# Dividing PE's operand instead of the gradient in a sequential scan

**Profiler page.** How to read it: one execution, slowest core, us unless ns; L and a number is a source line. 1 busy time by engine, 2 the same in 40 slices (tenths; PEclk the granted TensorE clock), 3 DMA queues, 4 the chain that set the end, 5 groups by cost and what they waited for, 6 DMA issues and landing times. The chain is left out here.

```text
span 3308.3 us, 125892 instructions
## 1 busy us (share of the span) xinstructions
PE 2216.3 (67%) x49112; PEld 1590.9 (48%) x49112; DVE 2739.7 (83%) x10608; ACT 1333.5 (40%) x4829; POOL 1111.6 (34%) x1329
## 2 busy tenths in 40 slices
PE   0000000377767669998999899998989999746689
PEld 0000000244444456666666666666666666523379
DVE  8799999798888967777777777777777777689976
ACT  0300200145555434444444444444444444433455
POOL 0000000078888733333333333333333333244400
PEclk9555555699999955555555555555555555567789
DMA  4000000133333322222222222222222222233212
GB/s 161 0 0 0 0 0 0 54 123 134 133 130 130 132 54 45 43 44 42 44 45 43 42 44 45 43 45 42 44 43 44 43 43 44 59 106 110 68 62 100
DMA packets 379967, 197.06 MB, mean 60 GB/s; under 512 B 260016, under 2 KB 349368, under 8 KB 378296
## 3 DMA queue, kind: packets, MB, share of 16 engines
q1 hardware_dynamic: 369400, 189.38, 20.0%
q10 hardware_dynamic: 10048, 0.43, 0.2%
HBM read 98.14 MB, written 91.52 MB: 57 GB/s over the span
## 5 line engine op out<-in xcount | busy, mean ns | idle before, releaser
L1007 POOL TENSOR_TENSOR scan_pairs<-scan_raw_sb,scan_pair_mask 128x128 f32<-128x128 f32 x392 | 173.1, 463 | 1095.8 <-ACT scan_raw_sb L1046 1095.8
L1069 ACT ACTIVATE scan_sc_root<-scan_st 128x1 f32<-128x1 f32 x784 | 158.9, 203 | 670.6 <-DVE scan_st L1269 666.4
L1142 PE MATMUL scan_z_ps<-scan_grad,scan_pairs 32*32 32x32 f32 x6264 | 269.2, 246 | 139.0 <-DVE scan_grad L1288 136.3
L999 POOL TENSOR_SCALAR scan_kq_blocks<-scan_kq_compact,constants 128x256 f32<-128x256 f32 x392 | 356.4, 924 | 9.4 <-DMA scan_kq_compact<-dram_kq_features 9.2
L728 PE MATMUL ps_qk<-constants,proj_w_nat 128*128 128x128 f32 x8 | 2.2, 435 | 510.0 <-DMA proj_b_row<-in_ttt_b_dram 510.0
L1148 PE MATMUL scan_w_ps<-scan_grad,scan_k_rows 32*64 32x32 f32 x6264 | 341.9, 300 | 0.0
L1288 DVE SCALAR_TENSOR_TENSOR scan_grad<-scan_sc_zc,scan_sc_e,scan_sc_mq 128x32 f32<-128x32 f32 x784 | 212.1, 271 | 146.7 <-ACT scan_sc_mq L1075 145.8
L424 DVE SCALAR_TENSOR_TENSOR pool<-pool,limits 128x12768 f32<-128x12768 f32 (+2 forms) x24 | 322.1, 13422 | 12.5 <-ACT pool L409 11.7
L1142 PEld LDWEIGHTS scan_z_ps<-scan_grad,scan_pairs 32*32 32x32 f32 x6264 | 165.3, 136 | 296.3 <-DVE scan_grad L1288 293.4
L1130 PE MATMUL scan_z_ps<-scan_w_state,scan_kq_blocks 64*32 64x32 f32 x6272 | 253.0, 244 | 26.6 <-ACT scan_w_state L1058 12.4
L1075 ACT ACTIVATE scan_sc_mq<-scan_sc_m,scan_sc_rq 128x32 f32<-128x32 f32 x784 | 252.1, 322 | 33.5 <-DVE scan_sc_m L1279 11.8
(11 more groups left out here) (283 smaller groups left out, 5697.3 us busy)
## 6 DMA issues: line engine op xcount, KB each, us to landing
dram_scan_rows<-proj_row SPq DMA_DIRECT2D x98, 272.0 KB, 2.1
scan_rows<-dram_scan_rows SPq DMA_DIRECT2D x784, 34.0 KB, 2.0
dram_kq_features<-proj_kqT SPq DMA_DIRECT2D x98, 256.0 KB, 2.1
scan_kq_compact<-dram_kq_features SPq DMA_DIRECT2D x196, 128.0 KB, 2.3
image<-in_x_dram SPq DMA_DIRECT2D x8, 1568.0 KB, 19.6
dram_q_tokens<-proj_qk_rotated SPq DMA_DIRECT2D x98, 128.0 KB, 1.7
dram_scan_outputs<-scan_zbar SPq DMA_DIRECT2D x784, 16.0 KB, 1.6
fin_z<-dram_scan_outputs SPq DMA_DIRECT2D x14, 896.0 KB, 4.9
```

The lines of the kernel that those rows point to most:

```text
L999: nc.gpsimd.tensor_scalar(kqE[:, p, :, :, j // 2, j % 2, :], kqc[:, j // 2, :, p * CH:(p + 1) * CH, :], k.chan_head[:, j % 2:j % 2 + 1], N ...
L1142: last = nc.tensor.matmul(out[rows_of(r)], pairs[rows_of(r)], grads[rows_of(r)], start=False, stop=True)
```

**Starting point.**

- time, median of 3 (lowest, highest): 3311.73 us (3310.79, 3312.07)
- the profiled execution's own time: 3310.1 us
- its span: 3308.3 us
- PE / weight load / DVE / ACT / GpSimd busy: 67% / 48% / 83% / 40% / 34%
- granted TensorE clock, slices 11 to 33 of 40: mostly 0.5 of full speed
- steps of the scan: 784

**Task.**

```python
def _ln_l2_bwd(Z, tgt, g, b):
    D = Z.shape[-1]
    mu = Z.mean(-1, keepdims=True)
    var = ((Z - mu) ** 2).mean(-1, keepdims=True)
    std = jnp.sqrt(var + EPS_IN)
    xh = (Z - mu) / std
    gxh = (g * xh + b - tgt) * g
    return (D * gxh - gxh.sum(-1, keepdims=True) - xh * (gxh * xh).sum(-1, keepdims=True)) / (D * std)

def step(carry, inp):
    W1c, b1c = carry
    xq, xk, xv, et = inp
    Z1 = xk @ W1c + b1c
    grad = _ln_l2_bwd(Z1, xv - xk, g, bb)
    Attn1 = jnp.tril(xq @ xk.swapaxes(-1, -2))
    b1_bar = b1c - jnp.tril(et) @ grad
    Z1_bar = xq @ W1c - et * Attn1 @ grad + b1_bar
    last_eta = et[..., -1, :, None]
    W1n = W1c - (last_eta * xk).swapaxes(-1, -2) @ grad
    b1n = b1c - (last_eta * grad).sum(-2, keepdims=True)
    return ((W1n, b1n), xq + _ln(Z1_bar, g, bb, EPS_IN))
```

**Patch.** The gradient is formed from m and not from m divided by S, so it is S times what it was. ACT scales a copy of PE's other operand, the pairs and the key rows, by 1/S (`rq`) for each chunk, 128 columns in one instruction, and the rate of the bias sum by another. The dot product has the scale `rq` and takes the centred z (`zc`) from SBUF, where it took z from PSUM with the scale `r4`. ACT waits for pairs and key rows in PE's place, and the pairs and key rows lie in one tile.

```diff
--- before.py
+++ after.py
@@ -889,6 +889,7 @@
 
 
 
+
     with ExitStack() as ctx:
         def sb(name, shape):
             return ctx.enter_context(nc.sbuf_tensor("scan_" + name, shape, F32))
@@ -909,15 +910,16 @@
         kq_rows = sb("kq_compact", [P, 3 * PAST])
         kqc = kq_rows[:, 0:4 * RING].rearrange("p (a g m t) -> p a g m t", a=2, g=2, t=CS)
         kqE = sb("kq_blocks", [P, 2, 2, CH, 2, 2, CS])
-        kblk = sb("k_rows", [P, 2, CH, 2, HD])
         g2l = sb("g2_lr", [P, 2, CH, HD])
         raw_sb = sb("raw_sb", [P, 2, HALF, PW])
-        pair = sb("pairs", [P, 2, CH, 2, PW])
+        lhs = sb("lhs", [P, 2, CH, 2 * PW + 2 * HD])
+        pair, kblk = lhs[:, :, :, 0:2 * PW], lhs[:, :, :, 2 * PW:]
+        lhs_s = sb("lhs_scaled", [P, 2, 2 * PW + 2 * HD])
         zb = sb("zbar", [P, 2, CH, HD])
         st = sb("st", [P, 6])
-        y, yc, zc, m, mq, junk = (sb("sc_" + n, [P, HD]) for n in ("y", "yc", "zc", "m", "mq", "junk"))
+        y, yc, zc, m, junk = (sb("sc_" + n, [P, HD]) for n in ("y", "yc", "zc", "m", "junk"))
         grad = sb("grad", [P, 2, HD])
-        ysum, root, rq, r4, e = (sb("sc_" + n, [P, 1]) for n in ("ysum", "root", "rq", "r4", "e"))
+        ysum, root, rq, rate_s, e = (sb("sc_" + n, [P, 1]) for n in ("ysum", "root", "rq", "rate", "e"))
 
         z_ps, zb_ps = ([pb(f"{n}_ps{i}") for i in range(2)] for n in ("z", "zbar"))
         w_ps = pb("w_ps", 2)
@@ -932,8 +934,8 @@
         z_ready, grad_ready, w_updated, w_copied = (sem(n) for n in ("z_ready", "grad_ready", "w_updated", "w_copied"))
         sum_ready, mean_ready = sem("grad_sum_ready"), sem("grad_sum_mean_ready")
         zbar_done, zb_ready = sem("zbar_done"), sem("zb_ready")
-        stat_done, y_done, rq_ready, yc_done, zc_done, root_ready, m_ready, r4_ready, mq_ready, e_done = (
-            sem("scan_" + n) for n in ("stat", "y", "rq", "yc", "zc", "root", "m", "r4", "mq", "e"))
+        stat_done, y_done, rq_ready, yc_done, zc_done, root_ready, m_ready, lhs_ready, rate_ready, zbar_added, e_done = (
+            sem("scan_" + n) for n in ("stat", "y", "rq", "yc", "zc", "root", "m", "lhs", "rate", "zbar_added", "e"))
 
         def load_rows(sp, T, p):
             ins = k.row_dram[bass.ds(T, 1)].rearrange("o (n t) (h r) -> h (o t) n r", n=CH, r=ROW)
@@ -1002,7 +1004,7 @@
                 def masked(T, p, half):
                     pool.wait_ge(raw_ready, 2 * T + half + 1)
                     for s in range(2):
-                        out = pair[:, p, half * HALF:(half + 1) * HALF, s, :]
+                        out = pair[:, p, half * HALF:(half + 1) * HALF, s * PW:(s + 1) * PW]
                         raw = raw_sb[:, half, :, s * CS:(s + 1) * CS]
                         last = nc.gpsimd.tensor_tensor(
                             out.rearrange("p n (h i) -> p n h i", i=CS),
@@ -1033,7 +1035,7 @@
                 def key_rows(T, p, h):
                     if h == 0:
                         act.wait_ge(rows_loaded[p], rows_in(T))
-                    nc.scalar.activation(kblk[:, p, :, h, :], rows[:, p, :, 0:HD], ACT.Copy,
+                    nc.scalar.activation(kblk[:, p, :, h * HD:(h + 1) * HD], rows[:, p, :, 0:HD], ACT.Copy,
                                          scale=khead[:, h:h + 1]).then_inc(kblk_ready, 1)
 
                 def raw_out(T, half):
@@ -1067,12 +1069,17 @@
                         c = T * CH + n
                         act.wait_ge(stat_done, c + 1)
                         nc.scalar.activation(root[:], st[:, 2:3], ACT.Sqrt).then_inc(root_ready, 1)
-                        act.wait_ge(rq_ready, c + 1)
-                        nc.scalar.activation(r4[:], rq[:], ACT.Square).then_inc(r4_ready, 1)
                         if c > 0:
                             state_out(c)
-                        act.wait_ge(m_ready, c + 1)
-                        nc.scalar.activation(mq[:], m[:], ACT.Copy, scale=rq[:]).then_inc(mq_ready, 1)
+                        if n == 0:
+                            act.wait_ge(kblk_ready, (T + 1) * 2)
+                        if n % HALF == 0:
+                            act.wait_ge(pair_ready, 2 * T + n // HALF + 1)
+                        act.wait_ge(rq_ready, c + 1)
+                        if c > 1:
+                            act.wait_ge(zbar_added, c - 1)
+                        nc.scalar.activation(lhs_s[:, n % 2, :], lhs[:, p, n, :], ACT.Copy, scale=rq[:]).then_inc(lhs_ready, 1)
+                        nc.scalar.activation(rate_s[:], last_rate[:], ACT.Copy, scale=rq[:]).then_inc(rate_ready, 1)
                         if n == 0:
                             raw_out(T, 1)
                         if n == 2 and T > 0:
@@ -1146,14 +1153,15 @@
                     for r in range(PAIRS):
                         half = slice(64 * (r % 2), 64 * (r % 2) + 64)
                         last = nc.tensor.matmul(w_ps[half, r // 2 * 512:r // 2 * 512 + HD],
-                                                kblk[rows_of(r), p, n, :, :].rearrange("p h d -> p (h d)"),
+                                                lhs_s[rows_of(r), n % 2, 2 * PW:],
                                                 grad[rows_of(r), n % 2, :], start=False, stop=True, skip_group_check=True)
                     return last
 
                 def through_zbar(p, n):
                     for r in range(PAIRS):
-                        nc.tensor.matmul(zbar(n)[rows_of(r)], pair[rows_of(r), p, n, 1, :], grad[rows_of(r), n % 2, :],
-                                         start=False, stop=False, skip_group_check=True)
+                        last = nc.tensor.matmul(zbar(n)[rows_of(r)], lhs_s[rows_of(r), n % 2, PW:2 * PW], grad[rows_of(r), n % 2, :],
+                                                start=False, stop=False, skip_group_check=True)
+                    last.then_inc(zbar_added, 1)
 
                 def zbar(n):
                     return zb_ps[n // HALF][:, (n % HALF) * HD:(n % HALF + 1) * HD]
@@ -1188,16 +1196,14 @@
                         end = c == TILES * CH - 1
                         if not end:
                             pe.wait_ge(grad_ready, c + 1)
-                            if n % HALF == 0:
-                                pe.wait_ge(pair_ready, 2 * T + n // HALF + 1)
-                            through_z(z_of(n + 1), pair[:, p, n, 0, :], grad[:, n % 2, :]).then_inc(z_ready, 1)
-                            if n == 0:
-                                pe.wait_ge(kblk_ready, (T + 1) * 2)
+                            pe.wait_ge(lhs_ready, c + 1)
+                            through_z(z_of(n + 1), lhs_s[:, n % 2, 0:PW], grad[:, n % 2, :]).then_inc(z_ready, 1)
                             state_update(p, n).then_inc(w_updated, 1)
                         if n % HALF == 0 and (T > 0 or n > 0):
                             pe.wait_ge(zb_ready, 2 * T if n else 2 * T - 1) if 2 * T > 0 else None
                         else:
                             pe.wait_ge(grad_ready, c + 1)
+                            pe.wait_ge(lhs_ready, c + 1)
                             pe.wait_ge(w_copied, c + 1)
                         queries_base(p, n, n % 2)
                         through_zbar(p, n)
@@ -1279,21 +1285,20 @@
                         nc.vector.scalar_tensor_tensor(out=m[:], in0=u, scalar=root[:], in1=yc[:],
                                                        op0=ALU.mult, op1=ALU.add).then_inc(m_ready, 1)
                         dve.wait_ge(m_ready, c + 1)
-                        dve.wait_ge(r4_ready, c + 1)
-                        nc.vector.tensor_tensor_reduce(out=junk[:], in0=z, in1=m[:], scale=r4[:], scalar=0.0,
+                        dve.wait_ge(zc_done, c + 1)
+                        nc.vector.tensor_tensor_reduce(out=junk[:], in0=zc[:], in1=m[:], scale=rq[:], scalar=0.0,
                                                        op0=ALU.mult, op1=ALU.add, accum_out=e[:]).then_inc(e_done, 1)
                         dve.wait_ge(e_done, c + 1)
-                        dve.wait_ge(zc_done, c + 1)
-                        dve.wait_ge(mq_ready, c + 1)
-                        nc.vector.scalar_tensor_tensor(out=grad[:, n % 2, :], in0=zc[:], scalar=e[:], in1=mq[:],
+                        nc.vector.scalar_tensor_tensor(out=grad[:, n % 2, :], in0=zc[:], scalar=e[:], in1=m[:],
                                                        op0=ALU.mult, op1=ALU.subtract).then_inc(grad_ready, 1)
                         if not (T == TILES - 1 and n == CH - 1):
                             dve.wait_ge(grad_ready, c + 1)
+                            dve.wait_ge(rate_ready, c + 1)
                             even = n == 0 and p == 0 and T > 0
                             if even:
                                 dve.wait_ge(mean_ready, T // 2)
                             nc.vector.scalar_tensor_tensor(out=gsum[:, (n + 1) % CH, :], in0=grad[:, n % 2, :],
```

(2 more changed lines are left out.)

**Outcome.** The edit saved 1.9% of the run time.

The kernel after takes 3249.38 us (median of 4, 3247.85 to 3250.25), the kernel before 3311.26 us (median of 4, 3309.30 to 3312.07) beside it. The ratio is 0.9814, with a 95% interval of 0.9801 to 0.9827: 62 us or 1.9% less, clear of the noise.

A forecast was written before the change was run, and what follows sets the result against it. The prediction took the scan's 784 serial steps, a ring of DVE and PE, as the bound: 0.13 x 784 = 102 us, times 5.5 / 8 = 70, less 5 for ACT's queue; 3311.7 - 65 = 3247 us, range 3215 to 3288.

The forecast's parts named there:

- A step can give 0.13 us, 102 us in all: Scan, DVE's gradient: without the wait for ACT's scaling of m, 0.13 us can go from each of 784 steps, 102 us.
- Two steps of eight, and a tile's last in every second tile, give nothing, because PE has no idle there: Scan steps taken as bound by PE gain nothing; 5.5 of 8 steps gain, so 102 us becomes 70 us.
- All other steps gain the same 0.13 us: Scan: the 5.5 of 8 steps not bound by PE each gain 0.13 us, 70 us in all.
- The scaled copy costs no wait: ACT's scaled copy of PE's operand, 128 columns, under 0.49 us, is ready before the gradient ends; no wait.
- The strongest way to slower: Scaled copy, queued late on ACT, comes after the gradient and PE waits: 0.05 us more a step, about 3350 us.
- No time from reading the centred z instead of PSUM: DVE's dot product in the scan: taking centred z in place of PSUM was forecast to cost or gain no time.
- 5 us off for ACT's fuller queue: ACT in the scan: its fuller queue was forecast to take 5 us off the 70 us gain.
- the chance of 0.87 for faster: Whole kernel: the prediction gave faster a chance of 0.87, same 0.06 and slower 0.07.

**Why the prediction was right where it was, and where it was not.**

**The main cause.** The time fell by 62 us, from 3311.3 to 3249.4 us, because the scan's gradient no longer waits for ACT to divide m by S. In 765 of the 784 steps that division ended last before the gradient. DVE's idle ahead of its gradients fell from 146.7 to 28.1 us. A kernel that differs from the one before only in that the gradient takes the divided m of the chunk before, so that nothing waits for this chunk's, took 3247.5 us against 3312.6: the wait alone is worth 65 us.

**A step can give 0.13 us, 102 us in all.** The mechanism was right, the size too low. The idle before the gradient fell by 118.6 us, 0.151 us a step, since what is left without the wait is 0.036 us and not the 0.057 us taken from the dot product's row. That row had a second wait in it, which the prediction did not see: with the scale 1/S in place of ACT's square its idle fell from 44.9 to 29.7 us. Together 133.8 us were taken out of DVE's idle there. That ACT's square was this second wait is argued from the rows, as no run changed the scale alone.

**Two steps of eight, and a tile's last in every second tile, give nothing, because PE has no idle there.** This held. The steps whose PE work is the next tile's products and a part of the bias took 2.15 and 2.11 us before and take 2.15 and 2.11 us after (in odd tiles 0.01 to 0.02 us less), and the step behind the additional sum in every second tile took 2.16 and takes 2.17 us. DVE's idle at the start of a step, where it waits for PE, rose by 34.6 us. With three of four bias products left out of both kernels, the change was worth 78.5 us in place of 62, and the first of those steps fell from 2.15 to 1.91 us. That PE holds the other one, and the one behind the additional sum, rests on the traces alone, where PE is busy without a gap from one chunk's products to the next's (2.11 of 2.11 us in the one, after, and 2.14 of 2.14 us in the other, before and after).

**All other steps gain the same 0.13 us.** They did not, and this step failed too. Counted from 0, steps 1, 2 and 4 of a tile's eight gave 0.08 to 0.23 us, step 0 of the odd tiles 0.13, step 3 nothing and step 7 at most 0.05. In step 7 the cause is the stretched dot product, told below: with z from PSUM that step took 1.95 and 2.00 us in place of 2.08 and 2.12. In step 3 the trace shows another product of DVE with both operands in SBUF, the one that writes `scan_sc_yc`, beside GpSimd's work. Between 1200 and 2800 us it took there on average 0.48 and 0.31 us (even and odd tiles), where it took 0.31 and 0.21 before. No run tested that.

**The scaled copy costs no wait.** This held. It takes 0.40 us, estimated at under 0.49, and is ready at 2007.69 in the step shown, where the gradient ends at 2008.11. The strongest way to slower, PE waiting for the copy, was not seen: in none of the 784 steps did the copy end after the gradient.

**No time from reading the centred z instead of PSUM.** This step failed. The dot product had one operand in PSUM and one in SBUF; with both in SBUF it can be stretched when GpSimd's work falls on it: 152 of 784 instances took over 0.27 us, up to 0.717 us, where none took over 0.253 us before. Its mean rose from 251 to 278 ns. Put back to PSUM alone, in the kernel after, it made the time 3237.4 us, 12 us less than 3249.4. That all 152 stretched instances overlap an instruction of GpSimd is read from the trace; no run took GpSimd's work away. The Trainium skill states the rule in "SBUF — State Buffer", section "Who interferes with whom": a DVE instruction with two SBUF inputs contends with a GpSimd instruction that reads SBUF, and one with at most one SBUF input, outside the 2-port modes, does not. The traces agree in part: of the dot products that overlap an instruction of GpSimd, 152 of 301 were stretched with both operands in SBUF and none of 301 with z from PSUM; why the other 149 were spared is open.

**5 us off for ACT's fuller queue.** No run shows this term. ACT's copy is never late, and DVE's wait for the scaled rate is 0.2 us in all. The one wait for ACT that grew is that of the bias sum for the mean, in every second tile, from 13.9 to 23.7 us. ACT's queue is not its cause: in both kernels ACT starts the mean 1.62 us after the step's first DVE product and sits idle before it until PE's additional sum is there, and with the old work on ACT, in the kernel that takes the divided m of the chunk before, the wait grew to 21.0 us as well. It is the limit of PE in that step, which shows here.

**Why the sum was within 3 us all the same.** In part this was luck: the errors of the forecast of 3247 us nearly cancelled. DVE's idle lost 133.8 us instead of 102. From it go 44.4 us in steps that PE holds (34.6 at the start of a step, 9.8 at the bias sum) and 29.0 us of longer DVE instructions (2768.7 busy against 2739.7; 21.7 of it the dot product), which leaves 60 us of the 62. The prediction had these two at 32 us (102 less 70) and at zero, and 5 us for ACT's queue. It put what is taken out 32 us too low and what comes back 36 us too low. The forecast was a gain of 1.95% and the measured one is 1.9%; the chance of 0.87 for faster is borne out as a gain clear of the noise, not as one of 2% or more.

**What to carry to other kernels.**

In a ring of dependent small instructions, look at which input of the joining instruction ends last; moving a scaling from it to an operand that is known earlier pays for that wait in each round that no other engine holds, even if the moved work is larger (128 columns in 0.40 us in place of 32 in 0.32). Then count, step by step, which steps have another engine at its limit, since these give nothing. And before taking an operand from SBUF instead of PSUM on DVE, ask whether its other operand lies in SBUF too and whether GpSimd works at that time; while a longer wait hides the instruction the cost does not show, as here, where it was nothing in the kernel with that wait and 12 us in the one without.

**What the runs showed of the hardware.**

- A part that costs nothing alone can cost time in combination: with both of the dot product's operands in SBUF the kernel before took 3312.0 us against 3312.6 with z from PSUM, and the kernel after 3249.4 against 3237.4.
- A stretched DVE instruction can last as long as GpSimd's. In the kernel after, the product of line 1277, both operands in SBUF, 0.17 us otherwise, took 0.64 us beside one GpSimd instruction of 0.63 us:

```profile
2021.43 0.63 POOL L994 TENSOR_TENSOR scan_g_lr<-scan_g,scan_rows 128x256 f32<-128x256 f32 x1
2021.46 0.64 DVE L1277 SCALAR_TENSOR_TENSOR scan_sc_yc<-scan_sc_ysum,scan_sc_y 128x32 f32<-128x32 f32 x1
```

- Two 32-row products of PE on different parts of the array take as long as one: two together and one alone both show two records' time, 0.41 to 0.42 us each. Leaving one of a pair out did not shorten its step (2.11 us in both), leaving out both of the other pair shortened its step by 0.24 us.
- In a step of the kernel before, ACT's scaling ended at 2003.89 and DVE's gradient began 0.15 us later; after DVE's own read-out alone it begins 0.04 us later. So the end of an instruction on another engine is not the moment at which the waiting one starts.
